# Causal attention in three rounds of four blocks a head, with the denominators of both halves in one visit

**Trace summary.** One profiled execution on the slowest core, in us unless ns is written; L12 is line 12 of the kernel. 1 busy time (PEld: TensorE's weight loads), 2 busy tenths in 40 slices (PEclk: granted clock), 3 DMA queues, 4 the chain that ended last, 5 costly groups with the idle time before them and its releaser, 6 DMA issues. The chain is left out here.

```text
span 2245.1 us, 43083 instructions
## 1 busy us (share of the span) xinstructions
PE 1962.0 (87%) x11841; PEld 1457.1 (65%) x11842; DVE 1364.7 (61%) x3636; ACT 1076.4 (48%) x2254; POOL 1178.5 (52%) x1160
## 2 busy tenths in 40 slices
PE   4852999999699999999999999999999999965760
PEld 2542888888466676677777677777677777643650
DVE  6765344444467776656787656777657787553652
ACT  5322333333455555555655546655655655411760
POOL 3454223332226556536677726677736677832673
PEclk8765999999899999999999999999999999987985
DMA  9652333333322112111221111211111211122988
GB/s 334 210 196 81 50 50 52 50 51 52 85 77 55 53 53 55 41 27 56 64 62 49 37 29 56 58 43 51 39 27 55 58 46 49 28 95 84 215 140 255
DMA packets 206841, 177.80 MB, mean 79 GB/s; under 512 B 85538, under 2 KB 188791, under 8 KB 206016
## 3 DMA queue, kind: packets, MB, share of 16 engines
q1 hardware_dynamic: 176128, 143.11, 21.3%
q0 software_dynamic: 28800, 27.74, 8.2%
q10 hardware_dynamic: 1728, 4.73, 0.5%
HBM read 95.19 MB, written 80.85 MB: 78 GB/s over the span
## 5 line engine op out<-in xcount | busy, mean ns | idle before, releaser
L928 POOL TENSOR_TENSOR c_den<-c_den,c_p 128x512 f32<-128x512 f32 (+3 forms) x576 | 552.7, 960 | 351.2 <-ACT c_p L1231 278.4
L1231 ACT ACTIVATE c_p<-PS 128x512 f32<-128x512 f32 (+3 forms) x768 | 350.0, 487 | 326.9 <-PE PS L2433 215.5
L2454 PE MATMUL PS<-c_p,c_vh 128*64 128x256 f32 (+1 forms) x2816 | 335.8, 352 | 0.0
L2402 PE MATMUL PS<-c_k,c_q 128*128 128x512 f32 (+2 forms) x768 | 287.3, 375 | 12.7 <-DVE c_max L1798 5.4
L2425 PE MATMUL PS<-c_q,c_k 128*128 128x512 f32 (+2 forms) x768 | 291.9, 384 | 3.0 <-issue 1.8
L2454 PEld LDWEIGHTS PS<-c_p,c_vh 128*64 128x64 f32 x2816 | 198.1, 137 | 105.7 <-issue 52.1
L872 POOL DMA_INDIRECT acc<-b_y,b_tok x72 | 112.2, 1558 | 280.7 <-ACT b_y L1109 261.8
L2426 PE MATMUL PS<-c_q,c_k 128*128 128x512 f32 (+2 forms) x768 | 258.1, 347 | 0.0
L1222 ACT ACTIVATE c_q<-PS 64x512 fp32r<-64x512 f32 x256 | 151.2, 591 | 169.3 <-PE PS L2389 166.0
L1798 DVE CUSTOM_DVE_ANT_0 PS<-PS,c_maskq 128x128 f32<-128x128 f32 (+3 forms) x256 | 127.0, 500 | 150.8 <-PE PS L2402 143.3
L1798 DVE CUSTOM_DVE_ANT_0 PS<-PS,c_maskq,c_max 128x128 f32<-128x128 f32 (+3 forms) x256 | 143.1, 559 | 106.3 <-PE PS L2402 80.1
(11 more groups left out here) (293 smaller groups left out, 3941.8 us busy)
## 6 DMA issues: line engine op xcount, KB each, us to landing
c_vh<-c_v SPq DMA_DIRECT2D x64, 256.0 KB
c_rrow<-rden SPq DMA_DIRECT2D x63, 256.0 KB, 3.6
b_xt<-routed SPq DMA_DIRECT2D x72, 130.0 KB
routed<-b_empty SPq DMA_DIRECT2D x32, 289.0 KB, 9.2
d_xe<-routed SPq DMA_DIRECT2D x32, 289.0 KB
b_w12T<-in_w12T_dram SPq DMA_DIRECT2D x16, 512.0 KB, 12.1
acc<-X SPq DMA_DIRECT2D x16, 512.0 KB
X<-acc SPq DMA_DIRECT2D x16, 512.0 KB, 7.1
```

The source lines that it names most:

```text
L928: pool.tensor_tensor(c_den[c][:, off:], c_den[c][:, off:], p, ALU.add).then_inc(s_cPa, 1)
L1231: act.activation(c_p[:, P_AT[m]:P_AT[m] + WIDTH[m]], PS[:, ST_BANK[m % ROUND], skip:skip + WIDTH[m]], ACT.Exp, scale=ATT_SCALE).then_inc(s ...
L2402: pe.matmul(PS[:, 2 + use[0], 0:max(w, 256)], c_q1[h][:, t * P:(t + 1) * P], c_k1[h][:, c * 512:c * 512 + max(w, 256)], start=True, stop=T ...
L2454: ins = pe.matmul(dst, c_vh[h][:, j, :], moving, start=(j == 0), stop=(t0 == 2 + a))
```

**Old kernel.**

- median of 3 runs: 2244.84 us (2243.91 to 2252.25)
- profiled execution: 2247.07 us, its span 2245.1 us
- TensorE (PE) busy: 1962.0 us, 87% of the span
- VectorE (DVE) busy: 1364.7 us, 61%
- GpSimd (POOL) busy: 1178.5 us, 52%
- ScalarE (ACT) busy: 1076.4 us, 48%
- L928 POOL, sums into `c_den`: 576, 552.7 us
- L1231 ACT, exponentials: 768, 350.0 us
- L2454 PE, outputs: 2816, 335.8 us

**Computes.**

```python
def _L1_attn_ref(x, Q, K, V, W):        # d_query = d_value = 64, d_embed = 256, 16 heads
    sq = math.sqrt(d_query / d_embed)
    sv = math.sqrt(d_value / d_embed)
    q = jnp.einsum('qdh,bcd->bhcq', Q, x) * sq
    k = jnp.einsum('qdh,bcd->bhcq', K, x) * sq
    v = jnp.einsum('vdh,bcd->bhcv', V, x) * sv
    att = jnp.einsum('bhcq,bhCq->bhcC', q, k) / d_query
    att = jnp.where(causal, att, -jnp.inf)
    p = jax.nn.softmax(att, axis=-1)
    y = jnp.einsum('bhcC,bhCv->bhcv', p, v)
    z = jnp.einsum('dvh,bhcv->bcd', W, y) * (math.sqrt(d_embed / d_value) / num_heads)
    return z
...
x = x + _L1_attn_ref(_layernorm(x, axis=-1), L1_attn_Q, L1_attn_K, L1_attn_V, L1_attn_W)
```

**Patch.** Rounds hold four blocks, so a head has three; the number of score banks stays three. The fourth call of `outputs_of` at the end of the head goes, and its blocks are taken by the other three calls. With three rounds the places of the exponentials alternate with the parity of the head. Both halves' `denominators` are computed in the next head, after the seventh maximum, into bank 7 instead of 6; the sums of the first half have two buffers for that. `invert` moves behind the same maximum on VectorE, and the copy of the keys on GpSimd ahead of the fifth block. To make room, `xn[0]` shares its place with routing buffers and gets a wait.

```diff
-        ROUND = 3
+        ROUND = 4
...
+        R_SIZE = [sum(WIDTH[r * ROUND:(r + 1) * ROUND]) for r in range(ROUNDS)]
+        P_SIZE = R_SIZE[0] + R_SIZE[1]
+        R_AT = ((0, R_SIZE[0], 0), (R_SIZE[1], 0, R_SIZE[1]))
+        P_AT = [[R_AT[h][m // ROUND] + sum(WIDTH[m // ROUND * ROUND:m]) for m in range(len(BLOCKS))] for h in range(2)]
+        ST_BANK = (4, 5, 1)
+        STB = len(ST_BANK)
...
-        c_den = [place(f"c_den_{c}", [P, 512]) for c in range(NC2)]
+        c_den = [[place(f"c_den_{h}", [P, 512]) for h in range(2)], [place("c_den_late", [P, 512])] * 2]
...
             def invert(H, h):
-                dve.wait_ge(s_cD, H * NC2 + 2 * NC2)
-                dve.reciprocal(c_rden[h][:, :], PS[:, 6, 256:384]).then_inc(s_cr, 1)
+                dve.wait_ge(s_cD, H + 3)
+                dve.reciprocal(c_rden[h][:, :], PS[:, 7, 256:384]).then_inc(s_cr, 1)
...
-                maxima(4, 5)
-                if hd:
-                    invert(H - 1, 1 - h)
-                maxima(6)
+                maxima(4, 5, 6)
                 if fetch:
                     low_xT(b + 1, 0, table)
                 maxima(7)
+                if hd:
+                    invert(H - 1, 1 - h)
...
-            def denominators(H, c):
-                pe.wait_ge(s_cPa, H * len(BLOCKS) + (2 * ROUND + (4, len(BLOCKS))[c]))
-                if c == 0:
-                    pe.wait_ge(s_cyn, H * (2 * NC2) + 3 * NC2)
-                for g in range(4):
-                    ins = pe.matmul(PS[g * 32:(g + 1) * 32, 6, 256:384], c_pick[:, c, :], c_den[c][:, g * P:(g + 1) * P],
-                                    start=(c == 0), stop=(c == NC2 - 1))
+            def denominators(H, h):
+                pe.wait_ge(s_cPa, H * len(BLOCKS) + (2 * ROUND + len(BLOCKS)))
+                pe.wait_ge(s_cyn, H * (2 * NC2) + 4 * NC2)
+                for c in range(NC2):
+                    for g in range(4):
+                        ins = pe.matmul(PS[g * 32:(g + 1) * 32, 7, 256:384], c_pick[:, c, :], c_den[c][h][:, g * P:(g + 1) * P],
+                                        start=(c == 0), stop=(c == NC2 - 1))
                 ins.then_inc(s_cD, 1)
...
                 maxima(5)
-                if hd:
-                    denominators(H - 1, 1)
                 scores_t(H, h, 5)
...
                     projections(0)
                     maxima(7)
+                    if hd:
+                        denominators(H - 1, 1 - h)
                     projections(1)
...
                 maxima_ahead(1)
-                denominators(H, 0)
                 outputs_of(2)

                 maxima_ahead(2)
...
                     for m in (1, 2):
                         scores_t(H + 1, 1 - h, m)
                     mask_t(0, 1, 2)
-                outputs_of(3)
                 if h == 0 and zs:
```

More of the change, by code:

```diff
@@ L230, in network @@
         CHUNKS = [(t, c) for t in range(QT) for c in range(t // 4 + 1)]
-        ROUND = 3
+        ROUND = 4
         ROUNDS = len(BLOCKS) // ROUND
         WIDTH = [512 - max(0, j * P - c * 512) for c, j in BLOCKS]
-        P_SPLIT = max(sum(WIDTH[r * ROUND:(r + 1) * ROUND]) for r in range(0, ROUNDS, 2))
-        P_SIZE = P_SPLIT + max(sum(WIDTH[r * ROUND:(r + 1) * ROUND]) for r in range(1, ROUNDS, 2))
-        P_AT = [P_SPLIT * (m // ROUND % 2) + sum(WIDTH[m // ROUND * ROUND:m]) for m in range(len(BLOCKS))]
+        R_SIZE = [sum(WIDTH[r * ROUND:(r + 1) * ROUND]) for r in range(ROUNDS)]
[4 more added lines that the diff above has]
+        STB = len(ST_BANK)
         ST_BANK = (4, 5, 1)
@@ L259, in network @@
         c_yT = [place(f"c_yT_{n}", [P, S]) for n in range(2)]
-        xn = [place(f"xn{g}", [P, G, D]) for g in range(S // GT)]
+        xn = [None, place("xn1", [P, G, D])]
         c_spread = nc.alloc_sbuf_tensor_at("c_spread", [P, 4, NC2, DQ], F32, offset=at[0] - 4 * G * D)
@@ L276, in network @@
         r_rows = [place(f"r_rows{n}", [P, G, W_ROW]) for n in range(2)]
+        xn[0] = nc.alloc_sbuf_tensor_at("xn0", [P, G, D], F32, offset=at[0])
         r_xT = place("r_xT", [P, KD, GT])
@@ L912, in head_adds @@
                     off = max(0, j * P - c * 512)
-                    pool.wait_ge(s_cP, H * len(BLOCKS) + (m + 1 + ROUND))
-                    done, p = H * len(BLOCKS) + (m + 2 * ROUND), c_p[:, P_AT[m]:P_AT[m] + WIDTH[m]]
+                    den = c_den[c][h]
+                    done, p = H * len(BLOCKS) + (m + 2 * ROUND), c_p[:, P_AT[h][m]:P_AT[h][m] + WIDTH[m]]
+                    if c > 0 and j == 0:
+                        if nxt or hd + 1 < NH:
+                            copy_k(H + 1, 1 - h)
+                        continue
+                    pool.wait_ge(s_cP, H * len(BLOCKS) + (m + 1 + STB))
                     if j == 0:
-                        pool.wait_ge(s_cD, H * NC2 + (c + 1))
+                        pool.wait_ge(s_cD, H + 1)
                         pool.sem_inc(s_pass, 1)
-                        if c == 0:
-                            pool.tensor_copy(c_den[c][:, :], p).then_inc(s_cPa, 1)
+                        pool.tensor_copy(den[:, :], p).then_inc(s_cPa, 1)
                     elif j == 1 and c > 0:
+                        pool.wait_ge(s_cD, H + 2)
                         pool.sem_inc(s_pass, 1)
-                        pool.tensor_tensor(c_den[c][:, :], c_p[:, P_AT[m - 1]:P_AT[m - 1] + WIDTH[m - 1]], p, ALU.add).then_inc(s_cPa, 2)
+                        pool.tensor_tensor(den[:, :], c_p[:, P_AT[h][m - 1]:P_AT[h][m - 1] + WIDTH[m - 1]], p, ALU.add).then_inc(s_cPa, 2)
                     else:
@@ L927, in head_adds @@
                         pool.sem_inc(s_pass, 1)
[L928 to L931, removed]
+                        pool.tensor_tensor(den[:, off:], den[:, off:], p, ALU.add).then_inc(s_cPa, 1)
+                    if route and m % 3 == 2:
                         for n, a in enumerate(ROUTE_AT):
-                            k = (hd - a - 6) * 4 + m // ROUND
+                            k = (hd - a - 6) * 4 + m // 3
                             if 0 <= k < G * K1:
@@ L1152, in make_xn @@
                 act.wait_ge(s_stat, g + 3 if isinstance(batch, int) and batch == 0 else 5)
+                if g == 0 and not (isinstance(batch, int) and batch <= 1):
+                    act.wait_ge(s_dxs, batch * 32 - 32)
+                    act.sem_inc(s_pass, 1)
                 for q in range(G):
@@ L1222, in split_hi, with probabilities @@
                 act.activation(dst, src, ACT.Copy).then_inc(s_cqs, 1)
-            def probabilities(H, m):
+            def probabilities(H, h, m):
                 skip = P if WIDTH[m] == P else 0
@@ L1230, in probabilities @@
                 act.wait_ge(s_cPa, H * len(BLOCKS) + (m // ROUND * ROUND + ROUND))
-                act.activation(c_p[:, P_AT[m]:P_AT[m] + WIDTH[m]], PS[:, ST_BANK[m % ROUND], skip:skip + WIDTH[m]], ACT.Exp,
+                act.activation(c_p[:, P_AT[h][m]:P_AT[h][m] + WIDTH[m]], PS[:, ST_BANK[m % STB], skip:skip + WIDTH[m]], ACT.Exp,
                                scale=ATT_SCALE).then_inc(s_cP, 1)
@@ L1260, in splits_hi @@
                         split_hi(H + 2, h, c, part)
-                probabilities(H, 3)
+                probabilities(H, h, 3)
                 if hd:
@@ L1265, in head_exps @@
                 for m in (4, 5):
-                    probabilities(H, m)
+                    probabilities(H, h, m)
                 if fetch:
@@ L1271, in head_exps @@
                 for m in (6, 7):
-                    probabilities(H, m)
+                    probabilities(H, h, m)
                 if not fetch:
                     splits_hi(0, 2)
-                probabilities(H, 8)
+                probabilities(H, h, 8)
                 if fetch:
@@ L1279, in head_exps @@
                 take_y(H, pair, h, 0, c_yT[hp % 2])
-                probabilities(H, 9)
+                probabilities(H, h, 9)
                 if follows:
@@ L1290, in head_exps @@
                     for m in (0, 1, 2):
-                        probabilities(H + 1, m)
+                        probabilities(H + 1, 1 - h, m)
                 if splits(b, hd + 3):
@@ L1346, in _ @@
             take_first_v(14, 15)
-            for m in range(ROUND):
-                probabilities(0, m)
+            for m in range(STB):
+                probabilities(0, 0, m)
             batch_exps(0, False, True)
@@ L1823, in normalise_last @@
                     cols = slice(c * 512, (c + 1) * 512)
-                    dve.wait_ge(s_cD, H * NC2 + (2 * NC2 + c + 1))
+                    dve.wait_ge(s_cD, H + (3 + c + 1))
                     dve.tensor_tensor(yT[DQ:P, cols], yT[DQ:P, cols], PS[DQ:P, 4 + c, :], ALU.mult).then_inc(s_cym, 1)
@@ L2343, in _ @@
             pe.sem_inc(s_cPa, 2 * ROUND)
-            pe.sem_inc(s_cP, ROUND)
+            pe.sem_inc(s_cP, STB)
             pe.sem_inc(s_cyn, 2 * NC2)
-            pe.sem_inc(s_cD, NC2)
+            pe.sem_inc(s_cD, 2)
             pe.sem_inc(s_cz, QT)
@@ L2417, in scores_t @@
```

(16 more changed lines are left out.)

**Effect.** Slower: a run takes 1.1% more time than it did.

| | before | after |
|---|---|---|
| median, 8 runs each | 2246.91 us | 2271.54 us |
| range | 2243.91 to 2252.25 us | 2268.49 to 2275.33 us |
| profiled execution, its span | 2247.07 us, 2245.1 us | 2265.04 us, 2263.3 us |

The ratio is 1.0107, with a 95% interval of 1.0094 to 1.0121.

The account below looks back on a forecast made before the run. TensorE was taken to bound the kernel, so only its time between products counts. Saved visits 35 us, less 19 us for bare heads and 6 us for filled ones, gave 10 us gained, perhaps more: 2233.0 us, range 2212 to 2252.

Parts of the forecast that it names:

- TensorE bounds the attention: Attention stretch: TensorE is busy all the time, every other engine has a quarter or more to spare.
- The open wait at the start of a head: Next head's first masks to fourth score block: TensorE waits some 0.9 us in about 20 bare heads, 19 us back.
- the 0.2 us for signals: Head start: signal time added to the exponential's 0.40 us delay and 0.60 us length, freeing its bank after 1.2 us.
- 0.55 us of saved visits: Every head: one outputs round and the denominators' second visit saved, 0.55 us a head, 35 us over 64 heads.
- The estimate of 0.3 us for a visit of outputs less: Each head's outputs: dropping one round saves its entry and exit, partly hidden behind streaming products, 0.3 us.
- The estimate of 0.25 us for the denominators' second visit: Each head's denominators: merging saves 0.35 us and the entry, less 0.16 us of loads that move, taken as 0.25 us.
- 0.2 us in 28: Filled even heads: output projections come sooner after VectorE's maxima, costing 0.2 us in 28 heads, 6 us.
- The way to the other side that was named: Maxima's row by DMA: every head waits 0.5 us more, with bare gaps 2262 us; slower by over 0.5% had 0.17.
- a relief of ScalarE: First half's earlier eviction: might relieve ScalarE and gain perhaps a little more than 10 us; no size given.

**Why the prediction was wrong.**

The main cause: the last round of outputs stood at the start of the next head, where TensorE had to wait anyway, and its work was moved to where TensorE was already the limit. With that move alone, made on the kernel before, the time was 2271.79 us (ratio 1.0111); with all of the change but that move it was 2246.84 us (ratio 1.0006); the changed kernel takes 2271.54 us against 2246.91 us.

- That TensorE bounds the attention was right: it was busy all the time in a stretch of 100 us, and after the change for 96 to 98 us of such a stretch, at full clock.
- The open wait at the start of a head was foreseen: where the round of outputs is gone and nothing else stands between a head's first three masks and its fourth block of scores (a bare head), that block waits for the bank of the first exponential. The prediction put this at 0.9 us in about 20 heads. The trace shows 19 such heads, with 0.75 or 0.88 us of idle weight loading in 16 of them and 0.34 to 0.47 us in three where small products of the routing fill a part, 0.74 us in the mean. The step was right and the size nearly: the bank was free 0.92 to 1.05 us after the masks' start, not 1.2 us, as the 0.2 us for signals, which no row had given, was 0.05 us.
- The step that failed is what followed it: that 0.55 us of saved visits (0.3 us for one round of outputs less, 0.25 us for one visit of the denominators less) counts in every head, so that a bare head loses only 0.9 less 0.55, or 0.35 us. It loses 0.81 us (15.4 us over 19 heads). The prediction had one wait there, ScalarE's exponential; there are two. Behind that block comes the fifth chunk of the following head's maxima, which reads keys whose low part VectorE splits off last, after two maxima and a split of the queries. That split ends 1.8 us after the masks start, and the chunk begins at 1.8 to 2.0 us in the kernel before, in the changed one, with the round put back, with the round moved alone, and with the chunk moved to the front. Before, 0.1 to 0.2 us of idle loading just ahead of that chunk was the mark of it. So the stretch lasts as long with the outputs or without, the visit's saved entry and exit fall into it, and the outputs' own streaming comes on top in the earlier rounds: +0.22 us in the first (1.45 for 1.23 us) and +0.65 us in the second (1.88 for 1.23 us). A kernel in which VectorE makes that split earlier was not run.
- The estimate of 0.3 us for a visit of outputs less was too large. With the round moved alone, only the third head of each routed batch gained 0.3 us (the last head of all aside); the 38 heads that are neither bare, nor the fifteenth of a batch, nor at its end lost 5.7 us in all. Behind an output projection the saved time ran into the next wait: VectorE's sums of that projection end 0.26 us or more of idle loading there.
- The estimate of 0.25 us for the denominators' second visit (its own working gives 0.43 us, of which a part was taken to be hidden) was too large as well. With everything changed but the outputs' position, the same 38 heads gained 4.4 us, 0.12 us each, and the bare ones 0.1 us in all.
- The end of a batch was left out of the sum. There the merged denominators wait for the eviction of the second half, 2.27 us in the first of the three and 2.34 us in the others, and behind the first TensorE ran at half clock; the three pieces lost 7.1 us. Two value tiles ahead of the denominators cut that to 1.7 us and the kernel to 2260.02 us.
- Term by term: the forecast had the 19 bare heads lose 6.7 us, and they lost 15.4 us. It had the 38 others gain some 15 us (0.55 us each, less 0.2 us in 28), and they gained 6.5 us, 2.9 us of them in one head of the first batch, where an idle stretch of 3.39 us became one of 2.16 us. The ends of batch and the fifteenth heads had no terms of their own and lost 7.1 and 4.6 us. So the bare heads explain most of the measured loss, but only about a quarter of the distance between forecast and result.
- The way to the other side that was named, a wait for the maxima's row from its DMA, did not come: the waits of TensorE's products that end with it sum to 0.9 us after and 0.5 us before. It gave 2262 us: the right direction by luck, with the wrong mechanism and 17 of the 24.6 us (0.5 us in 64 heads on top of the forecast would be 2265 us). The forecast of 2233.0 us itself lies 1.8 us below its sum, 2244.84 less 10, for a relief of ScalarE that no term prices.

The Trainium skill, in "TensorEngine Tiling (Array Packing)", section Key Properties, says that changing the tiling mode drains TensorE. The traces fit this, though no run isolates it: the weight loads idle 0.10 to 0.37 us ahead of a visit of outputs and 0.17 to 0.39 us behind it. But a drain saved is only time saved where nothing else ends the next wait. The Trainium skill's "Perfetto Trace Analysis", section Optimization Strategy, tells the reader to find the gaps of the limiting engine and the semaphore each one waits on; here the gaps to look for were the ones that a move would open, and the second of them belonged to another engine than the first.

**What to carry to other kernels.**

Before work is taken out of a stretch of the limiting engine, write down when each later instruction there becomes ready, on every engine that feeds it, counted from a common mark; the stretch can't end before the latest of these, whatever is removed. A small idle time just ahead of an instruction (0.1 to 0.2 us here) can be the sign that its producer is already as late as the limiting engine, so that filler ahead of it is free and worth keeping. A price per visit, multiplied by all heads, is an upper bound until each kind of head has been looked at. A merged step inherits the latest of the waits of its parts: check the places where it has no neighbour to hide it, such as the end of an outer loop.

**What the hardware showed that was not expected.**

At the first end of a batch in the changed kernel TensorE had run at a granted clock of 1.00 and then idled for 2.27 us; in the windows behind, the clock was 0.70 and then 0.50, that is half of full speed, 1.2 for 2.4 GHz. A pair of weight loads for the values took 0.76 us for 0.42 us, and the piece with the end of that batch became 4.0 us longer, for 2.3 us of idleness.

The length of an idle stretch does not tell whether the clock falls. At the second and the third end of batch of the same trace TensorE idled for 2.34 us, and the clock stayed. The timeline of the weight loads at the second and, in the next fence, the windows behind:

```profile
1320.11 0.16 PEld L2474 LDWEIGHTS PS<-c_den,c_pick 128*32 128x32 f32 x8 [2.34 <-ACT c_yT L1225]
```

```profile
1321.00:1323.00 2.00, 2.00 (x10) 1.63 (x9) 0.78 (x1) 0.60 (x1) 0.74 (x1) 1.00 0.02 5
1323.00:1325.00 2.00, 2.00 (x11) 1.65 (x10) 0.00 (x0) 0.60 (x1) 0.00 (x0) 1.00 0.01 1
```

Nor is a shorter one safe. In the kernel before, in the fifteenth head of the first batch, a stretch of 1.34 us, with others of up to 0.70 us near it, was followed by half clock (again the weight loads, then the windows):

```profile
932.68 0.19 PEld L2402 LDWEIGHTS PS<-c_k,c_q 128*128 128x128 f32 x1 [1.34 <-DVE c_xT_lo L1761]
```

```profile
933.00:935.00 2.00, 1.78 (x12) 1.20 (x12) 1.45 (x4) 0.00 (x0) 0.47 (x1) 0.77 0.45 121
935.00:937.00 2.00, 2.00 (x8) 1.31 (x5) 0.00 (x0) 0.01 (x1) 0.00 (x0) 0.50 0.03 10
```

In the same head of the third batch 1.39 us were not, nor were 1.32 us at the first end of batch with the outputs put back:

```profile
965.00:967.00 2.00, 1.29 (x19) 1.03 (x20) 0.62 (x2) 0.54 (x2) 1.39 (x2) 1.00 0.00 0
967.00:969.00 2.00, 2.00 (x11) 1.64 (x10) 0.37 (x1) 0.60 (x1) 0.34 (x1) 1.00 0.02 5
```

That piece was 1.1 us longer than before. Of the other two ends of batch in the changed kernel, one lost 2.2 us and one only 0.8 us; the second is set against a piece of the kernel before in which the clock had fallen to 0.50, behind 2.20 us of idleness. What decides whether the clock falls stays open here. The Trainium skill, in "TensorE: Matmul & The Clock Gate", Part 1, says that the gate passes half of the pulses when TensorE has been idle, at 1.2 GHz; these traces agree on the level, with 0.50 behind 2.27 us of waiting.
